# Weighing and adding the experts' results on VectorE, with padded thin products and a new order of the work

### Which function is being tuned?

```python
x = x + attn_a(layernorm(x), ...)   # a decayed running sum over time, layer norm, one product
x = x + ffn(layernorm(x), ...)
x = x + attn_b(layernorm(x), ...)   # six small MLPs, a recurrence with an 8x8 state for each of 16 heads,
                                    #   layer norm, a gate, an MLP
x = x + ffn(layernorm(x), ...)

def ffn(x, w_router, w_gating, w_gate, w_up, w_down):   # E = 8 experts, H = 128, F = 512, no expert left out
    g = einsum('bsh,ehf->ebsf', x, w_gate)
    u = einsum('bsh,ehf->ebsf', x, w_up)
    expert_out = einsum('ebsf,efh->ebsh', silu(g) * u, w_down)
    cw = softmax(x @ w_router) * softmax(x @ w_gating / 0.1)
    cw = cw / (sum(cw) + 1e-9)
    return einsum('ebsh,bse->bsh', expert_out, cw)
```

### Which lines change?

- Every expert's bank is weighed and added by VectorE, in four fused operations (multiply by the weight, add `x`) of 128x128; the bank is free when the last of them is done. ScalarE's weighing and GpSimd's add stay in the code for experts whose `ADDS` is 0, and there are none.
- Thin products (`tokB`, the sixth `front_hidden`, the second half of `back_out`) take all 128 rows, padded with zeros, in place of 3, 25, 26 or 64; their columns stay the same.
- VectorE's `finish` is split in two tasks, and the transposes behind it wait for their half alone; the copy behind the first transposed block (`in_z` 0) goes from ScalarE to VectorE; 14 filler products in place of 8 run ahead of `output_weights`.
- `PE_SUMS` has other entries; the scheduler's durations, weights and leads are others, it prices a slow TensorE clock from the products' columns, and so the orders of all engines are others.

```diff
-PE_SUMS = dict(T2=[0, 1, 1, 0, 1, 1, 0, 1, 1, 1, 1, 1, 1, 1, 1, 0], W2=[0, 1, 1, 1, 1, 0, 1, 1, 1, 1, 1, 1, 1, 1, 1, 0])
+PE_SUMS = dict(T2=[1, 0, 1, 1, 1, 1, 0, 1, 0, 1, 1, 1, 1, 1, 1, 1], W2=[1, 1, 1, 1, 1, 1, 1, 1, 1, 1, 1, 1, 1, 1, 1, 1])
+ADDS = [1] * 64
-WEIGHT = dict(pe=1.47, act=1.36, dve=1.31, pool=1.14, sp=1.36)
+WEIGHT = dict(pe=1.47, act=1.37, dve=1.35, pool=1.29, sp=1.64)
...
-        out.append(pe(("down", g, 0), 0.41, ..., takes=((("y", e), on("act", "weigh", e, 1) if e < PASSES * E - 1 else on("dve", "add_last")),) if f == 0 else ()))
+        out.append(pe(("down", g, 0), 0.41, ..., takes=((("y", e), on("dve", "add", e) if ADDS[e] else on("act", "weigh", e, 1)),) if f == 0 else ()))
...
-    out = [dve(("finish", u), 2.8, on("dve", "W5", last), on("pool", "T4", last), ...)]
+    out = [dve(("finish", u, 0), 1.3, on("pool", "T4", last), ...),
+           dve(("finish", u, 1), 2.3, on("dve", "W5", last), on("dve", "finish", u, 0), port=True)]
...
-            self.busy = [(a, b) for a, b in self.busy if b > begin - GATE]
-            if begin > WARM and sum(min(b, begin) - max(a, begin - GATE) for a, b in self.busy) < GATE / 2:
-                time *= 1.75
+            more = time * slowed(self.busy, begin)
+            time += more
...
             def down(m, half):
...
-                    free[name] = (S["y_scaled"], e + 1)
+                    free[name] = (S["x_added"], e + 1) if ADDS[e] else (S["y_scaled"], weighed(e) + 1)
...
-                mm(dst[:, 0:2 * C], ones3[:], b_row[:], start=False)
-                mm(dst[:, 2 * C:3 * C], hid[0:LOW, 5, tok], b_low[0:LOW, 2, :]).then_inc(S["tokB_full"], 1)
+                mm(dst[:, 0:2 * C], ones_r[:], b_row[:], start=False)
+                mm(dst[:, 2 * C:3 * C], hid[:, 5, tok], b_low[:, 2, :]).then_inc(S["tokB_full"], 1)
...
-                    ins = mm(dst[:, tok], out_hid[0:ER + 1, 1, tok], b_o2r[0:ER + 1, :], start=False)
+                    ins = mm(dst[:, tok], out_hid[:, 1, tok], b_o2r[:], start=False)
...
-            def add_last():
+            def add_expert(q, e):
+
+                eg, j = E * q + e, q % BLOCKS
+                dve.wait_ge(S["y_full"], eg + 1)
+                if eg >= 1:
+                    dve.wait_ge(S["x_added"], eg)
+                dve.wait_ge(S["cw_rdy"], q + 1)
+                for i in range(G):
+                    ins = dve.scalar_tensor_tensor(out=xt(j)[:, i, :], in0=bank_of("y", eg)[:, i * P:(i + 1) * P],
+                                                   scalar=cw[:, q % 2, i, e:e + 1], in1=xt(j)[:, i, :], op0=ALU.mult, op1=ALU.add)
...
+                ins.then_inc(S["x_added"], 1)
+                dve.wait_ge(S["x_added"], eg + 1)
```

More of the change, by code:

```diff
@@ L116, in on, with added @@
     return engine, key
+def added(e):
+    return on("dve" if ADDS[e] else "pool", "add", e)
 def experts():
@@ L147, in experts @@
         after = (on("pe", "down", g - 1, 1),) if g else ()
-        out.append(pe(("down", g, 0), 0.41, on("dve", "hidden", g), *after, takes=((("y", e), on("act", "weigh", e, 1) if e < PASSES * E - 1 else on("dve", "add_last")),) if f == 0 else ()))
+        out.append(pe(("down", g, 0), 0.41, on("dve", "hidden", g), *after, takes=((("y", e), on("dve", "add", e) if ADDS[e] else on("act", "weigh", e, 1)),) if f == 0 else ()))
         out.append(pe(("down", g, 1), 0.41, on("pe", "down", g, 0)))
[L150 to L157, removed]
+    for e in range(PASSES * E):
+        before = ((added(e - 1),) if e else ()) + ((on("dve", "combine", e // E),) if e % E == 0 else ())
+        if ADDS[e]:
+            out.append(dve(("add", e), 1.1, on("pe", "down", FC * e + FC - 1, 1), on("dve", "combine", e // E), *before))
+        else:
+            out += [act(("weigh", e, 0), 0.63, on("pe", "down", FC * e + FC - 1, 1), on("dve", "combine", e // E), *before),
+                    act(("weigh", e, 1), 0.63, on("act", "weigh", e, 0)),
+                    pool(("add", e), 1.26, on("act", "weigh", e, 1), port=True)]
     return out
@@ L167, in weights, with copied, norm @@
                 pool(("split", i), 1.27, on("act", "split", i), *((on("pool", "split", i - 1),) if i else (on("dve", "mix", 1),)),
-                     *((on("pe", "gate", i // 2 * FC - 9),) if i >= 6 else (on("pe", "r", 1),) if i >= 2 else ()), port=True)]
+                     *((on("pe", "gate", i // 2 * FC - 9),) if i >= 6 else (on("dve", "inner", 1),) if i >= 2 else ()), port=True)]
     return out
-def norm(kind, n, after, z_act, z_after=(), stats=1.72, norm=0.7, port=False, centre=True, freer=None):
+def copied(kind, n):
+    return on("dve" if (kind, n) == ("in", 0) else "act", kind + "_z", n)
+def norm(kind, n, after, z_act, z_after=(), stats=1.32, norm=0.7, port=False, centre=True, freer=None):
     k = kind + "_"
@@ L185, in attn_a @@
     for q in range(BLOCKS):
-        out += norm("in", q, (on("sp", "x", 0),) + ((on("dve", "fold"),) if q == 0 else ()) if q < BU else (on("pe", "gate", 2),), 1.3)
+        out += norm("in", q, (on("sp", "x", 0),) + ((on("dve", "fold"),) if q == 0 else ()) if q < BU else (on("pe", "gate", 2),), 1.05)
+    out = [o for o in out if (o.engine, o.key) != ("act", ("in_z", 0))]
+    out.append(dve(("in_z", 0), 0.85, on("pe", "in_z", 0), on("act", "in_z", 1)))
     for s in range(UNITS * B):
         u = s // B
-        ready = tuple(on("act", "in_z", BU * u + k) for k in range(BU)) + (on("sp", "w_a"),)
+        ready = tuple(copied("in", BU * u + k) for k in range(BU)) + (on("sp", "w_a"),)
         order = (on("pe", "r", s - 1),) if s else ()
@@ L229, in ffn_input @@
                   act(("ffn_copy", q), 0.6, on("dve", "ffn_low", q)),
-                  pe(("route", q), 0.5, on("act", "ffn_copy", q), takes=((("route", q), on("dve", "combine", q)),)),
+                  pe(("route", q), 0.81, on("act", "ffn_copy", q), takes=((("route", q), on("dve", "combine", q)),)),
                   dve(("logits", q), 0.5, on("pe", "route", q), *((on("dve", "combine", q - 1),) if q else ())),
-                  act(("exp", q), 0.46, on("dve", "logits", q), table="exp"),
-                  dve(("combine", q), 1.75, on("act", "exp", q), *((on("act", "weigh", E * (q - 1) - 1, 1),) if q >= 2 else ()))]
+                  act(("exp", q), 0.32, on("dve", "logits", q), table="exp"),
+                  dve(("combine", q), 1.33, on("act", "exp", q), *((added(E * (q - 1) - 1),) if q >= 2 else ()))]
 def front(j):
@@ L246, in front @@
         z_after += tuple(on("pe", kind, j - 1, i) for kind in ("tokA", "tokB") for i in range(G))
-    out = norm("front", j, (on("pool", "add", E * (j + 1) - 1),), 0.9, z_after)
+    out = norm("front", j, (added(E * (j + 1) - 1),), 1.25, z_after)
     for k in range(6):
-        out += [pe(("front_hidden", j, k), 0.95, on("act", "front_z", j), *((on("pe", "front_hidden", j, k - 1),) if k else ()),
+        out += [pe(("front_hidden", j, k), 0.88, on("act", "front_z", j), *((on("pe", "front_hidden", j, k - 1),) if k else ()),
                    takes=((("hid", j, k), on("act", "front_hidden", j, k)),)),
@@ L357, in back, with slowed @@
                 dve(("y1", j, i), SUM, on("pool", "through", j, i), *((on("dve", "y1", j, i - 1),) if i else ()))]
-    out += norm("back", j, (on("dve", "y1", j, G - 1),), 1.25, stats=3.15, norm=2.95, port=True)
-    return out + [pe(("back_hidden", j), 1.87, on("act", "back_z", j),
+    out += norm("back", j, (on("dve", "y1", j, G - 1),), 1.1, stats=2.75, norm=2.6, port=True)
+    return out + [pe(("back_hidden", j), 1.92, on("act", "back_z", j),
                      takes=((("o_hid", j, 0), on("act", "back_hidden", j)), (("o_hid", j, 1), on("act", "back_hidden", j)))),
                   act(("back_hidden", j), 1.4, on("pe", "back_hidden", j), table="gelu"),
-                  pe(("back_out", j), 1.87, on("act", "back_hidden", j), takes=((("back_out", j), on("dve", "back_add", j)),)),
+                  pe(("back_out", j), 1.78, on("act", "back_hidden", j), takes=((("back_out", j), on("dve", "back_add", j)),)),
                   dve(("back_add", j), 0.69, on("pe", "back_out", j))]
+def slowed(busy, now):
+    if now < WARM:
+        return 0.0
+    share = 0.0
+    for back in (0.4, 1.3, 2.1, 3.0):
+        last = now - back
+        first = last - 3.41
+        work = 0.0
+        for a, b, w in reversed(busy):
+            if b <= first:
+                break
+            if a < last and b > a:
+                work += w * (min(b, last) - max(a, first)) / (b - a)
+        if work < 1700:
+            share += 0.23
+    return share
+WORK = dict(gate=1536, up=1536, down=512, T2=2048, W2=2048, front_hidden=930, tokA=1350, link=32, starts=1200, finish_T=512,
+            back_hidden=1224, back_out=2048, tokB=1024, route=128, kv=2048, r=1024, mid_out=1024, lend=0, lend_log=0)
 class Plan:
-    LN_STAGE = {("dve", "stats"): 0, ("pool", "stats"): 1, ("dve", "norm"): 2, ("pe", "z"): 3, ("act", "z"): 4, ("dve", "centre"): 5}
```

(71 more changed lines are left out.)

81 lines of the change are left out of this document (37 added, 44 removed).

### What did one profiled run look like?

The page is one execution under the profiler, slowest core; times in us unless marked ns, Lnnn a source line. Parts: engine busy times, 40 slices in busy tenths (PEclk is TensorE's granted clock), DMA queues, the critical chain, the costliest instruction groups (busy, mean ns, idle before and its releaser), DMA issues.

```text
span 915.4 us, 14063 instructions
## 1 busy us (share of the span) xinstructions
PE 871.5 (95%) x5282; PEld 738.6 (81%) x5282; DVE 558.2 (61%) x935; ACT 396.8 (43%) x873; POOL 405.9 (44%) x287
## 2 busy tenths in 40 slices
PE   7999999989998999999999999997999889999997
PEld 5987887878777989998676788986998768788886
DVE  5687542688739983219698796896214849543332
ACT  6262346533572333335637435333333343544332
POOL 3553220088306865636354663785654513211111
PEclk9999999999999999999998899999999979999999
DMA  9400000011001100022110111110002211000000
GB/s 285 100 1 1 1 1 1 1 69 47 24 1 47 58 13 24 1 89 76 66 47 24 47 47 47 48 47 12 24 1 93 93 47 58 1 1 12 1 1 13
DMA packets 20712, 35.90 MB, mean 39 GB/s; under 512 B 3062, under 2 KB 9636, under 8 KB 20644
## 3 DMA queue, kind: packets, MB, share of 16 engines
q1 hardware_dynamic: 20644, 35.00, 11.6%
HBM read 21.36 MB, written 13.63 MB: 38 GB/s over the span
## 4 chain that ended last, share of the span: by engine, by line
PE 81%; DVE 13%; issue 3%; ACT 1%; POOL 1%; SPq 0%; DMA 0%; DVEq 0%; POOLq 0%; ACTq 0%
PE bank L1274 79%; DVE sh_buf L1796 2%; PE bank L1300 1%; DVE w_a L2019 1%; DVE states L2017 1%; DVE state L1920 1%; DVE backs L2000 1%; DVE state L1931 1%; DVE normed L1664 0%; POOL rstd L905 0%; ACT sh_buf L1097 0%; DVE low L1702 0%; DVE work L1914 0%; DVE stats L1647 0%; DMA w_a<-in_Wo 0%
## 5 line engine op out<-in xcount | busy, mean ns | idle before, releaser
L1796 DVE TENSOR_TENSOR sh_buf<-sh_buf,bank 128x512 f32<-128x512 f32 x256 | 172.9, 684 | 266.8 <-PE bank L1274 214.1
L1274 PEld LDWEIGHTS bank<-w_down,sh_buf 128*128 128x128 f32 x2048 | 275.4, 195 | 54.4 <-DVE sh_buf L1796 30.5
L1274 PE MATMUL bank<-w_down,sh_buf 128*128 128x128 f32 x2048 | 296.3, 283 | 20.1 <-DVE sh_buf L1796 19.6
L1097 ACT ACTIVATE sh_buf<-bank 128x512 f32<-128x512 f32 x256 | 152.5, 599 | 275.9 <-PE bank L1274 216.7
L1274 PE MATMUL bank<-z_hi,w_lo 128*128 128x512 f32 x512 | 231.1, 451 | 0.8 <-ACT z_hi L1077 0.8
L1274 PE MATMUL bank<-z_lo,w_hi 128*128 128x512 f32 x512 | 204.4, 399 | 0.0
L1274 PE MATMUL bank<-z_hi,w_hi 128*128 128x512 f32 x512 | 204.3, 399 | 0.0
L981 POOL TENSOR_TENSOR x<-x,y_weighted 128x512 f32<-128x512 f32 x63 | 86.8, 1377 | 226.4 <-ACT y_weighted L1211 214.1
L1274 PEld LDWEIGHTS bank<-z_lo,w_hi 128*128 128x128 f32 x512 | 97.6, 191 | 24.2 <-DVE z_lo L1807 1.4
L1274 PEld LDWEIGHTS bank<-z_hi,w_lo 128*128 128x128 f32 x512 | 99.2, 194 | 13.3 <-issue 3.7
L1274 PEld LDWEIGHTS bank<-z_hi,w_hi 128*128 128x128 f32 x512 | 99.0, 193 | 9.0
(11 more groups left out here) (225 smaller groups left out, 960.0 us busy)
## 6 DMA issues: line engine op xcount, KB each, us to landing
trans_spill<-state SPq DMA_DIRECT2D x16, 512.0 KB, 2.6
backs<-trans_spill SPq DMA_DIRECT2D x16, 512.0 KB, 3.3
backs<-keep_spill SPq DMA_DIRECT2D x4, 1024.0 KB, 5.6
x<-in_x SPq DMA_DIRECT2D x4, 256.0 KB, 5.5
backs<-in_w_gate SPq DMA_DIRECT2D x4, 256.0 KB, 5.3
backs<-in_w_up SPq DMA_DIRECT2D x4, 256.0 KB, 5.6
keep_spill<-rkv SPq DMA_DIRECT2D x4, 256.0 KB, 2.5
keep_spill<-low SPq DMA_DIRECT2D x4, 256.0 KB, 2.6
```

The source lines that it names most:

```text
L1097: act.activation(s_buf[:, m % 2, :], bank_of("gate", m)[:], ACT.Silu).then_inc(S["silu_done"], 1)
L1274: return pe.matmul(dst, lhs, rhs, start=start, stop=stop, **kw)
L1796: dve.tensor_tensor(h_buf[:, m % 4, :], s_buf[:, m % 2, :], bank_of("up", m)[:], ALU.mult).then_inc(S["h_done"], 1)
```

### How fast was the old version?

| what | value |
|---|---|
| median of 3 runs | 919.16 us (919.03 to 919.55) |
| the profiled execution: its own time / the span of the trace | 917.1 us / 915.4 us |
| TensorE (PE) busy | 871.5 us, 95% of the span |
| VectorE (DVE) busy | 558.2 us, 61% |
| ScalarE (ACT) busy | 396.8 us, 43% |
| GpSimd (POOL) busy | 405.9 us, 44% |
| mean clock granted to TensorE | 0.975 of full speed |
| the chain that ended last | PE 81%, DVE 13%, issue 3%, ACT 1%, POOL 1% |

### Did it help?

New time over old: 0.9721, so faster.

| | before | after |
|---|---|---|
| median, measured side by side | 919.36 us | 893.62 us (893.0 to 894.58) |
| ratio, 95% interval | | 0.9721, 0.9704 to 0.9738 |
| span of the profiled execution | 915.4 us | 891.9 us |
| TensorE busy / span less busy | 871.5 / 43.9 us | 851.3 / 40.6 us |
| VectorE, ScalarE, GpSimd busy | 558, 397, 406 us | 600, 330, 312 us |

What follows compares the result with a forecast made beforehand. TensorE was taken to bound the kernel, 871.5 of 915 us busy. 6 us added for row sums, against about 10 of idle time and 7 of clock won, gave 11 us gained: 919.2 to 908 us, range 893 to 923.

Steps and rivals of the forecast that it cites:

- the sign: Whole kernel: faster, with chance 0.72; within 0.2% had 0.08 and slower 0.20.
- padding priced at nothing: Thin products on TensorE: padding adds rows and no columns, so it was priced at no time.
- Clock: 7 us of 23: TensorE's clock, mean 0.975, gives away about 23 us of full speed; shorter chains and new orders win 7.
- Idle time: 10 us of 37: TensorE's idle time after the first 6.5 us of start-up, some 37 us: shorter chains and new orders win about 10.
- VectorE gains 70.6 us of work: VectorE: 63 added sets of four fused operations at 1.12 us each, 70.6 us more, near 68% busy.
- the feared way: VectorE's order, 500 to 550 us: adds before hidden products lose 1.1 us at a fifth of 64, about 929; slower 0.20.
- Row sums, 6 us of bounding work: Three row sums moved from VectorE to TensorE: 2.0 us a sum of sixteen, 6 us more of bounding work.

### Why was the prediction too small?

The prediction had the sign, 908 us in place of 893.6, and a gain of 11 us where 25.7 came.

The main cause of the 25.7 us is the padding: alone it made the kernel 10.7 us faster, and without it the kernel after is 15.9 us slower. The rest comes from VectorE's adds and the new orders, which were made for each other and for the padding, so that their shares overlap.

**The step that failed: padding priced at nothing, since it adds rows and no columns.** With the thin products padded and nothing else the kernel took 908.6 in place of 919.3 us; with only the padding taken out of the kernel after it took 909.5 in place of 893.6 us, and TensorE's busy time rose from 851.3 to 867.0. (Putting the adds back on ScalarE and GpSimd at the same places in time cost 16.7 us as well, but only 6.1 once the orders were made for it.) A product's own columns say nothing of it: full and thin products took turns, and each change of the row count cost about 0.2 us; the weight load there no longer ran under the product before it, as it does for 0.11 us between full products. The output product's block took 3.23 us with eight changes, 2.07 with the same thin products in one bunch, 1.71 padded; with the low-rank products it comes to some 15 us of TensorE. Rows that would have shown it were in the trace before (busy us, mean ns): the thin products with 26 rows stood at 321 ns and the full ones between them at 313, where full ones of the same size elsewhere stood at 274.

```profile
L1274 PE MATMUL bank<-b_w,backs 128*128 128x128 f32 x72 | 10.0, 274 | 0.0
...
L1274 PE MATMUL bank<-b_o2r,states 26*128 26x128 f32 x32 | 7.7, 321 | 0.0
L1274 PE MATMUL bank<-b_w,states 128*128 128x128 f32 x32 | 7.4, 313 | 0.0
```

**Clock: 7 us of 23 were forecast from shorter chains.** Between the two profiled executions the mean clock rose from 0.975 to 0.984, which is 22.9 less 14.3 or 8.6 us of full speed. But the one before is at the low end of its kernel: its other executions showed 0.975 to 0.984, the middle one 0.981, and the four of the kernel after 0.984 to 0.989, the middle 0.986. By these it is some 5 us, an estimate (919 x 0.019 less 894 x 0.014). So the size is near the forecast, and its cause stays open. Three of the falls before stood behind thin products while TensorE was busy without a gap, at 0.53 to 0.57 over 18 us, and with only the output products padded two of the three were gone; but with the thin products thin in the new orders the clock stayed at 1.00 over 7 us behind each of the four output blocks, and the mean was 0.985 to 0.988, no lower than with the padding.

**Idle time: 10 us of 37 were forecast.** 3.3 us came. A quicker TensorE waits more: with padding alone its busy time fell by 20.8 us and its idle time rose by 12.4, for the old orders let VectorE's and GpSimd's operations collide (2.33 us for one of 0.69) and TensorE wait 9.25 us in one place. The new orders take this back: with the whole change, but the scheduler's old leads and weights, the kernel took 905.2 us and TensorE's idle time was 49.6 us, where it is 40.6 with the new ones.

**VectorE gains 70.6 us of work.** The adds cost 71, as said, but VectorE's busy time grew by 42 us only: three sums left it, and operations beside GpSimd's became shorter, the recurrence's 28 `state` updates from 46.1 us (23.9 + 22.2) to 39.2 (21.6 + 17.6). With nothing but the adds moved it grew by 61.1 us, and these updates took 41.5. The adds on VectorE are worth 6 us at most when the scheduler makes orders for either engine (899.7 with ScalarE and GpSimd), and cost 20.7 us when they are put into the old orders (940.0; TensorE's waits for the hidden products, VectorE's gated activations, rose from 19.6 to 35.4 us). So the feared way, adds ahead of the hidden products, is real; orders made for the adds avoided most of it. Two adds still stand so, and moving hidden products ahead of these and of three other tasks gave 890.2 us.

**Row sums, 6 us of bounding work.** 6.3 us more of TensorE it was, but taking the three sums back to VectorE made the kernel slower (903.6, with runs from 896.5 to 905.8): TensorE was busy 6.4 us less and idle 9.3 us more. In those stretches VectorE's chain, not TensorE's, is the limit.

In sum, TensorE's busy time in the two profiled executions, an estimate: -15.4 (padding) - 8.6 (clock) + 6.3 (sums) + 1.0 (fillers and others of that shape, 14.6 less 13.6) = -16.7 of the -20.2 measured; 3.5 us aren't assigned.

### What carries over to other kernels?

Price a matmul from the start of one to the start of the next in its place in the sequence, not from its columns: where products with few rows alternate with full ones, pad them with zeros or put them in one bunch. When a fixed order is kept and one engine becomes faster, look for the wait that comes up elsewhere before calling the part weak; the same padding was worth 11 us in old orders and 16 in orders made with it. Before a part of a gain is given to the clock, compare the clock of several executions: here one kernel's varied by 0.009 at nearly the same time. Where a wait names one releaser, look at what the waiting engine's next instruction needs too.

### What was unexpected of the hardware?

- A change of the number of rows between neighbouring products cost about 0.2 us, thin products in a bunch almost nothing (1.08 us for eight records against 0.99). At a change the weight load began with its own product; without one it began 0.11 us earlier, under the product before. The Trainium skill, TensorE: Matmul & The Clock Gate, section "Why this matters for your kernels", has a single product with 32 rows as slow as one with 128; the trace agrees for the bunch of 26 rows.
- The granted clock fell to 0.53 while TensorE had no idle gap, behind thin products among full ones in the old orders, and stayed at 1.00 there with them padded or in a bunch (490 to 497 us of both runs). In the new orders it stayed at 1.00 behind the thin ones too. What else a fall takes is open.
- A VectorE operation of 0.23 us took 2.36 us beside a GpSimd operation of 2.67 us.
